# Attention result in two PSUM banks, tables and positions on other paths, and one more shared unit behind the loop, in a one-core kernel of an SSM layer with a mixture of experts

## Chip, cores and metric

One core of one Trainium2 chip. The metric is the device time of one execution in microseconds; the median of several runs is quoted, and one further execution was profiled. TensorE does matmuls, VectorE, ScalarE and GpSimd elementwise work, SyncE only issues DMAs here. Each engine runs its own program in order; waits are on semaphores.

## What is computed

For 8 batches of 256 tokens with 128 features, one adaptive-norm block:

```python
mod = (silu(c) @ wmod).reshape(8, 6, 1, 128)       # sa, ca, ga, sb, cb, gb; |ga|, |gb| clamped to >= 0.25
h = layernorm(x) * (1 + ca) + sa
x = x + ga * ssm(h)       # h_t = a_disc * h_{t-1} + B_disc @ u_t;  y_t = Re(C @ h_t), a complex diagonal
h = layernorm(x) * (1 + cb) + sb
x = x + gb * ffn(h)
# ffn: mean of 2 shared experts (128 -> 512 -> 128, exact gelu) on every token,
#      plus 8 experts of the same size, the top 2 of each token weighted by a softmax of their gate values
```

## The kernel before

**Front.** The engines walk 12 steps (`STEPS`), one batch of 256 tokens entering per step. Batch b is normalised (ScalarE `norm1`), turned (TensorE `turn1`), scaled (ScalarE `affine`) and projected (TensorE `project`, into bank psV). VectorE multiplies by a rotation into bank psU1 (the product, L777, whose end `pq_done` frees psV) and runs two real scans (L789, L797). GpSimd turns the scans back (`demodulate`, L388). TensorE's `read_out` multiplies with the gated C (GpSimd, `gated_C`, three buffers) into bank psA. VectorE adds x (L771, result in SBUF tile `x2`), takes statistics and, after GpSimd's power (`inverse_deviation`, L394), normalises (`normal2`, L806). TensorE turns that (`turn_normal`), ScalarE scales it twice, as fp16 and fp32 (`affine2`), and the difference of both (`low`, L399 on GpSimd or L813 on VectorE) is the low half of the expert input. Gates follow (`gate`, into bank psG). In VectorE's step n, `front(n, n - 2)` first waits for `read_out(n - 2)` and adds, then does the product of batch n, the normalise of batch n - 3, statistics, the scans.

**Dispatch.** As soon as `low(b)` is done, SyncE issues four transposing DMAs for batch b (L314), which build the rows to be scattered. Tokens are handled in four quarters (`PARTS`): VectorE picks two experts (`choose`), TensorE ranks (`rank`), VectorE computes positions (`place`) and weights, and GpSimd scatters the quarter's rows to DRAM, eight indirect DMAs a quarter (`dispatch`, L416). `SENT_AT` says how many of quarter 0 are put between GpSimd's front jobs. When all 32 have landed, SyncE fetches the tiles.

**Shared experts.** 32 units (one hidden chunk of 128 for 512 tokens): three fp16 matmuls up (`up`), a gelu on ScalarE, one fp32 matmul down (`down`). `UNITS_TO` puts the first 11 into the steps; units up to `BEFORE` = 27 run ahead of the routed loop, `BEHIND` = 5 after it. A finished group goes through ScalarE (`shared_out`), is turned back by TensorE (`shared_back`) and added to `x2` by VectorE (`shared_base`).

**Routed loop.** 39 tiles of 128 rows; VectorE copies the expert's weights, TensorE turns rows, first layer, second layer, ScalarE gelu and scaling, GpSimd scatters results to DRAM. Then the five units, SyncE loads the results back in six pieces, TensorE sums pairs, VectorE gates and adds, SyncE stores.

Of the kernel before, what the change touches and what calls it, by code (L numbers as in the profile page):

```python
# [26 lines left out]
P = 128  # L27
BATCH, SEQ, D = 8, 256, 128
T = BATCH * SEQ
NT = T // P  # L30
# [4 lines left out]
GT = 4  # L35
# [5 lines left out]
BEHIND = 5  # L41
# [10 lines left out]
UNROLL = 4  # L52

# [45 lines left out]
def program(nc, x, first, wmod, params, consts, rb, w1, w2, b2, lowrow, out):  # L99
# [3 lines left out]
    with ExitStack() as ctx:  # L103
# [20 lines left out]
        sb2 = sb("sb2", [P, 1])  # L124
        halfc, tanhc, scT = sb("halfc", [P, BATCH]), sb("tanhc", [P, BATCH]), sb("scT", [P, BATCH])
        ssm, nsin = sb("ssm", [P, 24]), sb("nsin", [P, 1])
# [6 lines left out]
        CTga = sb("CTga", [P, 3, D])  # L133
# [14 lines left out]
        pos_f, pos = sb("pos_f", [P, NT, TOPK]), sb("pos", [P, NT * TOPK], I32)  # L148
# [6 lines left out]
        hs, yT = sb("hs", [P, 4, H]), sb("yT", [P, GT * P])  # L155
# [16 lines left out]
        sharedY = [psY, psA]  # L172
# [23 lines left out]
        gd_first = sem("gd_first")  # L196
# [47 lines left out]

        def job_of(u):
            return next(j for j, (_, first, end) in enumerate(JOBS) if first <= u < end)

        def job_behind(u, lag):

            return next((j for j, (_, _, end) in enumerate(JOBS[:-2]) if end - 1 + lag == u), None)  # L250

        OUT_LAG, BACK_LAG = 2, 4
# [95 lines left out]
        def _(pool):  # L348
# [14 lines left out]
            pool.wait_ge(m2_done, 1)  # L363
            g.tensor_tensor(ssm[:, 10:12], ssm[:, 9:10].to_broadcast([P, 2]), half_pow[:, 0:2], ALU.pow).then_inc(mod_pow, 1)
# [10 lines left out]
            g.memset(empty[:, NUMBER:NUMBER + 1], SKIP).then_inc(const_done, 1)  # L375

# [25 lines left out]
            def gated_C(b):  # L402
                pool.wait_ge(s_mt[b], 16)
                pool.wait_ge(s_par, 16)
                if b >= 3:
                    pool.wait_ge(at_done, b - 2)
                g.tensor_tensor(CTga[:, b % 3, :], mtab[:, b, 0, :], p_("CT"), ALU.mult).then_inc(ctga_done, 1)
# [21 lines left out]
            for n in range(BATCH + 3):  # L429
# [6 lines left out]
                if n == 0:  # L436
                    gated_C(1)
                if n + 2 < BATCH:
                    gated_C(n + 2)
                if n in (1, 2):  # L440
                    shared_low(n - 1)
                if n in SENT_AT:
                    dispatch(0, range(*SENT_AT[n]))
            dispatch(0, range(SENT_AT[max(SENT_AT)][1], TOPK * QT))
# [30 lines left out]
        def _(act):  # L475
# [3 lines left out]
            act.wait_ge(s_first, 16)  # L479
            s.activation(tanhc[:], fst[:, FIRST["cT"]], ACT.Tanh, scale=0.5).then_inc(tanhc_done, 1)  # L480
# [31 lines left out]

            def gates(b):
                act.wait_ge(gate_done, b + 1)
                s.activation(G[:, TB * b:TB * b + TB, :], psG[:, GATES:GATES + TB * NE].rearrange("p (i e) -> p i e", e=NE),
                             ACT.Copy, scale=1.0 / WSCALE).then_inc(gate_copied, 1)
# [27 lines left out]
            def shared_out(j):  # L544
# [6 lines left out]
                if first % UNITS_G == 0:  # L551
                    s.activation(yT[:], sharedY[j % 2][:], ACT.Identity, bias=sb2[:, 0:1], scale=1.0 / NS).then_inc(yT_done, 1)
                else:
                    s.activation(yT[:], sharedY[j % 2][:], ACT.Copy, scale=1.0 / NS).then_inc(yT_done, 1)
# [11 lines left out]
            for e in range(NS):  # L566
                act.wait_ge(s_w[e], 32)
                s.activation(sw1h[:, e * H:e * H + H], w1_raw[:, e, :], ACT.Copy, scale=WSCALE)
                s.activation(w1_raw[:, e, :], w1_raw[:, e, :], ACT.Copy, scale=WSCALE).then_inc(swhi_done, 1)
            high_k = 0  # L570
            for n in range(STEPS):
                if n + 2 < BATCH:
                    affine(n + 2)
                if n + 3 < BATCH:
                    norm1(n + 3)
                if 0 <= n - 3 < BATCH:
                    affine2(n - 3)
# [5 lines left out]
                for u in units_of(n):  # L583
                    gelu(u)
                    if (j := job_behind(u, OUT_LAG)) is not None:
                        shared_out(j)
                if n in (6, 8, 10):
                    ratio((n - 6) // 2)
            for u in range(FRONT_UNITS, BEFORE):
# [5 lines left out]
                if (j := job_behind(u, OUT_LAG)) is not None:  # L595
# [44 lines left out]
        def _(dve):  # L640
# [124 lines left out]
            def front(b, r):  # L765
# [12 lines left out]
                if 0 <= r - 1 < BATCH:  # L778
                    normal2(r - 1)
                if rest:  # L780
                    dve.wait_ge(x2_done, r + 1)
                    for i in range(TB * r, TB * r + TB):
                        last = v.bn_stats(stats[:, i, :], x2[:, i, :])
                    seen = note(last)
                if scan:
                    dve.wait_ge(pq_done, b + 1)
                    if b >= 2:
                        dve.wait_ge(*turned_back(b - 2))
                    v.tensor_tensor_scan(gs[:, b % 2, 0, :], decay, pq[:, 0, :], 0.0, ALU.mult, ALU.add)  # L789
# [6 lines left out]
                if scan:  # L796
                    v.tensor_tensor_scan(gs[:, b % 2, 1, :], decay, pq[:, 1, :], 0.0, ALU.mult, ALU.add).then_inc(scan_done, 1)  # L797

            def normal2(b):
# [4 lines left out]
                for j in range(TB):  # L804
                    i = TB * b + j
                    last = ts(xh2[:, b % 2, j, :], x2[:, i, :], mv2[:, i, 0:1], rstd2[:, i:i + 1], ALU.subtract, ALU.mult)  # L806
# [479 lines left out]
```

## Time and profile before

| | |
|---|---|
| median of 3 runs | 194.59 us (194.57 to 195.54) |
| profiled execution | 195.78 us, span of its instructions 193.9 us |
| TensorE busy | 161.9 us (83%), mean granted clock 0.974 |
| VectorE busy | 133.0 us (69%) |
| ScalarE busy | 116.9 us (60%) |
| GpSimd busy | 114.1 us (59%) |

All times below are microseconds from the start of the profiled span. The 1.9 us between the profiled time and its span lie around the instructions. Busy shares are averages over stages with different limits, so the timeline and the chain of waits say more than this table.

### The profile page before, as it was taken

How to read it: one execution, taken by the hardware profiler on the slowest of the kernel's cores; microseconds unless marked ns; L12 is line 12 of the kernel's file. 1: busy time of each engine (PE TensorE's matmuls, PEld its weight loads, DVE VectorE, ACT ScalarE, POOL GpSimd, SP SyncE). 2: the span in 40 equal slices, each digit the busy share in tenths (PEclk: the TensorE clock that was granted, in tenths of full speed). 3: DMA queues.
4: the chain of work that ended last, by engine and by line, in shares of the span. 5: the costliest groups of instructions: out<-in, count | busy, mean ns of one | idle time of the engine just before them, and what ended most of it. 6: DMA issues, size and time to landing. Idle time of an engine off the chain costs nothing.

```text
span 193.9 us, 5147 instructions
## 1 busy us (share of the span) xinstructions
PE 161.9 (83%) x1357; PEld 123.5 (64%) x1357; DVE 133.0 (69%) x578; ACT 116.9 (60%) x311; POOL 114.1 (59%) x165
## 2 busy tenths in 40 slices
PE   0540788673998999999959999999999999999892
PEld 0420676552754545444428999999999999984351
DVE  2999979999948555975127777777768758620275
ACT  3156234864245778966624788888888888765200
POOL 1725376675585777877710367777777877774000
PEclk9999999999589999999996999999999999999999
DMA  6946993022233354433212222222232222000865
GB/s 187 338 178 186 277 396 114 14 47 54 43 81 85 96 101 94 110 97 98 68 53 57 60 70 75 71 77 68 69 83 57 74 72 69 16 30 18 258 224 158
DMA packets 28168, 20.96 MB, mean 108 GB/s; under 512 B 12126, under 2 KB 23658, under 8 KB 28154
## 3 DMA queue, kind: packets, MB, share of 16 engines
q1 hardware_dynamic: 25440, 15.80, 29.1%
q0 software_dynamic: 2272, 4.24, 7.2%
q10 hardware_dynamic: 442, 0.76, 1.2%
q8 instruction: 6, 0.10, 0.2%
q14 instruction: 8, 0.07, 0.1%
HBM read 12.80 MB, written 6.34 MB: 99 GB/s over the span
## 4 chain that ended last, share of the span: by engine, by line
PE 39%; SPq 18%; POOL 13%; DVE 12%; issue 8%; DMA 8%; POOLq 0%; DVEq 0%; ACT 0%
SPq L314 17%; PE psY L1218 10%; PE psG L1218 9%; POOL expert_rows L416 7%; DMA w_raw<-expert_results 3%; PE psU L1205 2%; PE psU L1204 2%; PE psU L1203 2%; POOL gd L388 2%; DVE stats L678 2%; DMA fst<-in_first 1%; POOL rstd L394 1%; PE psT L1203 1%; DMA expert_rows<-rows,pos 1%; PE psT L1189 1%
## 5 line engine op out<-in xcount | busy, mean ns | idle before, releaser
L461 POOL DMA_INDIRECT expert_results<-results,to_row x39 | 39.1, 1003 | 20.4 <-issue 9.1
L416 POOL DMA_INDIRECT expert_rows<-rows,pos x32 | 31.7, 992 | 9.6 <-issue 9.3
L541 ACT ACTIVATE hs<-psU,par 128x512 f32<-128x512 f32 x32 | 21.9, 686 | 12.3 <-PE psU L1100 12.2
L613 ACT ACTIVATE hs<-psU,b_now 128x128 f32<-128x128 f32 x80 | 22.9, 369 | 8.9 <-PE psU L1205 6.5
L970 DVE COPY gs<-w1hl 128x1024 f16 x39 | 17.3, 444 | 10.9 <-issue 10.9
L1218 PE MATMUL psY<-gd,hs 128*128 128x128 f32 x160 | 22.2, 282 | 0.0
L1112 PE MATMUL psY<-hs,w_raw 128*128 128x512 f32 x42 | 22.0, 614 | 0.0
L1218 PE MATMUL psG<-gd,hs 128*128 128x128 f32 x152 | 21.1, 282 | 0.0
L1218 PEld LDWEIGHTS psY<-gd,hs 128*128 128x128 f32 x160 | 19.4, 192 | 0.0
L1218 PEld LDWEIGHTS psG<-gd,hs 128*128 128x128 f32 x152 | 18.5, 192 | 0.0
L1049 PE MATMUL psV<-h1T,par 128*128 128x256 f32 x16 | 8.1, 599 | 11.7 <-DVE psU L777 10.9
L454 POOL COPY to_row<-tags 128x1 int32 (+1 forms) x39 | 13.5, 345 | 6.1 <-DVE tags L964 6.0
L980 DVE COPY gd<-w_raw 128x512 f32 x39 | 16.8, 431 | 0.2 <-issue 0.2
L1205 PE MATMUL psU<-xgT,gs 128*128 128x128 f16 x80 | 15.3, 227 | 0.0
L1204 PE MATMUL psU<-xgT,gs 128*128 128x128 f16 x80 | 15.3, 226 | 0.0
L1203 PE MATMUL psU<-xgT,gs 128*128 128x128 f16 x80 | 15.2, 226 | 0.0
L1058 PEld LDWEIGHTS psA<-CTga,gd 128*128 128x128 f32 x64 | 12.2, 270 | 2.6 <-issue 1.0
L501 ACT ACTIVATE h1T<-psT,saT,ca1T 128x256 f32<-128x256 f32 x8 | 4.5, 564 | 14.7 <-PE psT L1042 14.7
L613 ACT ACTIVATE hs<-psT,b_now 128x128 f32<-128x128 f32 x40 | 11.4, 369 | 3.1 <-PE psT L1205 3.1
L1098 PE MATMUL psU<-h2T,sw1h 128*128 128x512 f16 x32 | 12.3, 385 | 0.6 <-issue 0.5
L1058 PE MATMUL psA<-CTga,gd 128*128 128x128 f32 x64 | 12.4, 357 | 0.5 <-POOL gd L388 0.5
L1049 PEld LDWEIGHTS psV<-h1T,par 128*128 128x128 f32 x16 | 3.5, 271 | 14.4 <-issue 9.9
(239 smaller groups left out, 466.8 us busy)
## 6 DMA issues: line engine op xcount, KB each, us to landing
w_raw<-in_w SPq DMA_DIRECT2D x20, 256.0 KB, 6.1
xg<-expert_rows SPq DMA_DIRECT2D x39, 65.0 KB, 1.8
x_sb<-in_x SPq DMA_DIRECT2D x4, 256.0 KB, 4.8
mtab<-modulation SPq DMA_DIRECT2D x8, 128.0 KB, 3.2
w_raw<-expert_results SPq DMA_DIRECT2D x4, 256.0 KB, 6.0
w_raw<-expert_results SPq DMA_DIRECT2D x2, 512.0 KB, 5.6
expert_results<-results,to_row POOLq DMA_INDIRECT x39, 2.2
expert_rows<-empty SPq DMA_DIRECT2D x9, 65.0 KB, 1.9
```

The lines of the kernel that those rows point to most:

```text
L314: sp.dma_start_transpose(halves[:, i2, k, D * half:D * half + D], h2T[:, half, SEQ * b:SEQ * b + SEQ]).then_inc(s_rows[b // (BATCH // PART ...
L416: g.indirect_dma_start(rows_dram, bass.IndirectOffsetOnAxis(ap=pos[:, n:n + 1], axis=0), rows[:, n // TOPK, n % TOPK, 0:ROW], None).then_i ...
L461: g.indirect_dma_start(back_dram, bass.IndirectOffsetOnAxis(ap=to_row[:, n:n + 1], axis=0), yg[:, n, :], None, bounds_check=T * TOPK - 1, ...
L541: s.activation(hs[:, u % 4, :], hidden_of(u)[:], ACT.Gelu, bias=p_("b1")[:, r:r + 1], scale=1.0 / WSCALE).then_inc(act_done, 1)
L613: last = s.activation(hs[:, n, ch * P:ch * P + P], routedU[n][:, ch * P:ch * P + P], ACT.Gelu, bias=b1_now[:, n, ch:ch + 1], scale=1.0 / W ...
L970: v.tensor_copy(w1_now[:, n % 2, :], w1hl[:, bass.ds(e, 1), :]).then_inc(r_first, 1)
L1058: last = mm(psA[:, D * j:D * j + D], gd[:, b % 2, k, P * j:P * j + P], CTga[:, b % 3, :], start=k == 0, stop=k == 1)
L1112: mm(sharedY[j % 2][:], w2_raw[:, e, ch * P:ch * P + P], hs[:, u % 4, :], start=u == JOBS[j][1], stop=u == JOBS[j][2] - 1).then_inc(down_d ...
L1203: mm(o, high, xgT[:, n, 0, :], start=True, stop=False)
L1204: mm(o, high, xgT[:, n, 1, :], start=False, stop=False)
L1205: last = mm(o, low, xgT[:, n, 0, :], start=False, stop=True)
L1218: last = mm(o, hs[:, n, c128], w2_now[:, n % 2, c128], start=False, stop=ch == HC - 1)
```

## The change

- `read_out` writes psA and psG in turn (`outX`). VectorE adds x in place in the bank, takes statistics and normalises from there; ScalarE copies the result to `x2` afterwards (`keep_residual`, new). `read_out(b)` waits for the copy of batch b - 2 instead of the add of b - 1. Gates move from psG to psT1, with waits against `turn1`.
- `front` does the product (in step 2 also the scans) and the normalise ahead of the add; on TensorE `turn1` goes ahead of `read_out`, and `read_out(7)` goes behind the units of step 7. VectorE's work after step 7 is written out in a new order.
- `small_halves`: the high halves move to ScalarE. Expert numbers of quarter 0 and all positions go through PSUM. ScalarE runs a gelu on 8 columns ahead of the first tanh.
- GpSimd: the first power goes behind the memsets; all gated C get their own buffer and are made in steps 0 to 2; `low` of batch 4 goes to VectorE; `SENT_AT` changes.
- Units: 12 in the front steps, 26 ahead of the loop, 6 behind it. The turn-back and addition of the last group before the loop move from the loop's start to its end; `yT` gets two buffers, the shared sums the banks psY, psA, psY, psG, psY.

```diff
-BEHIND = 5
+BEHIND = 6
+GATED_AT = {0: (1, 2), 1: (3, 4), 2: (5, 6, 7)}
-SECOND_BANK_FROM = 9
-SENT_AT = {7: (0, 1), 8: (1, 4), 9: (4, 6), 10: (6, 7)}
-POOL_LOW_TO = 5
+SECOND_BANK_FROM = 8
+SENT_AT = {7: (0, 1), 8: (1, 3), 9: (3, 8)}
+POOL_LOW_TO = 4
-UNITS_TO = [0, 0, 0, 0, 0, 1, 2, 3, 5, 7, 9, 11]
+UNITS_TO = [0, 0, 0, 0, 0, 1, 3, 4, 6, 8, 10, 12]
...
+        sharedY = [psY, psA, psY, psG, psY]
+        outX = [psA, psG]
...
+            s.activation(warm[:], fst[:, FIRST["cT"]], ACT.Gelu)
             s.activation(tanhc[:], fst[:, FIRST["cT"]], ACT.Tanh, scale=0.5).then_inc(tanhc_done, 1)
...
+            def keep_residual(b):
+                act.wait_ge(xh2_done, b + 1)
+                s.activation(x2[:, TB * b:TB * b + TB, :], residual(b), ACT.Copy).then_inc(x2_done, 1)
...
             for n in range(STEPS):
+                if 0 <= n - 3 < BATCH:
+                    keep_residual(n - 3)
                 if n + 2 < BATCH:
                     affine(n + 2)
+                if 0 <= n - 3 < BATCH:
+                    affine2(n - 3)
                 if n + 3 < BATCH:
                     norm1(n + 3)
...
             def front(b, r, scaled=True):
-                if rest:
-                    dve.wait_ge(at_done, r + 1)
-                    tt(x2[:, i2, :], psA[:, 0:SEQ].rearrange("p (j d) -> p j d", d=D), x_sb[:, i2, :], ALU.add).then_inc(x2_done, 1)
                 if scan:
...
+                if scan and r == 0:
+                    both_scans(b, decay)
+                if scaled and 0 <= r - 1 < BATCH:
+                    normal2(r - 1)
+                if rest:
+                    dve.wait_ge(at_done, r + 1)
+                    tt(residual(r), residual(r), x_sb[:, i2, :], ALU.add).then_inc(added_done, 1)
...
             def small_halves():
+                dve.wait_ge(rwh_done, 1)
+                stt(rw_l[:], p_("rW"), WSCALE, rw_h[:], ALU.mult, ALU.subtract)
+                stt(rb_l[0:1, :], rb_sb[:], WSCALE, rb_h[0:1, :], ALU.mult, ALU.subtract)
+                stt(sb2[:], p_("sb2")[:, 0:1], 1.0, p_("sb2")[:, 1:2], ALU.mult, ALU.add).then_inc(rw_done, 1)
...
-            for n in range(STEPS):
+            for n in range(BATCH):
                 front(n, n - 2)
...
+                if n == 6:
+                    choose(0)
+            place(0)
+            weights(0)
+            front(BATCH, BATCH - 2)
+            low(4)
+            front(BATCH, BATCH - 1, scaled=False)
+            normal2(BATCH - 2)
+            low(5)
+            choose(1)
+            normal2(BATCH - 1)
+            low(6)
+            place(1)
+            weights(1)
+            low(7)
+            choose(2)
             place(PARTS - 2)
...
-                if isinstance(t, int) and t + k == 0:
-                    shared_base(len(JOBS) - 2)
...
+            shared_base(len(JOBS) - 2)
             for n, (start, end) in enumerate(PIECES):
...
             def read_out(b):
...
-                if b >= 1:
-                    pe.wait_ge(x2_done, b)
+                if b >= 2:
+                    pe.wait_ge(x2_done, b - 1)
...
             turn_rows(0, 0)
-            shared_back(len(JOBS) - 2)
             tile_steps(pe, routed)
             pe.wait_ge(r_act, TILES)
+            shared_back(len(JOBS) - 2)
```

## Rows read from the trace of the kernel before

**Rows 1.** The page's chain that ended last, shares of the span

```profile
PE 39%; SPq 18%; POOL 13%; DVE 12%; issue 8%; DMA 8%; POOLq 0%; DVEq 0%; ACT 0%
SPq L314 17%; PE psY L1218 10%; PE psG L1218 9%; POOL expert_rows L416 7%; DMA w_raw<-expert_results 3%; PE psU L1205 2%; PE psU L1204 2%; PE psU L1203 2%; POOL gd L388 2%; DVE stats L678 2%; DMA fst<-in_first 1%; POOL rstd L394 1%; PE psT L1203 1%; DMA expert_rows<-rows,pos 1%; PE psT L1189 1%
```

**Rows 2.** Timeline of GpSimd, 0 to 105: start, length, engine, line, operation

```profile
37.71 1.18 POOL L388 TENSOR_TENSOR gd<-gs,turn 128x512 f32<-128x512 f32 x1
...
61.12 0.72 POOL L394 TENSOR_TENSOR rstd<-ve,half_pow 128x2 f32<-128x2 f32 x1 [1.76 <-DVE ve L795]
62.04 1.04 POOL L416 DMA_INDIRECT expert_rows<-rows,pos  x1 [0.20 <-issue]
...
96.89 0.96 POOL L416 DMA_INDIRECT expert_rows<-rows,pos  x1 [0.30 <-issue]
```

**Rows 3.** SyncE's queue: the transposing DMAs in its timeline, and their landing

```profile
36.70 44.09 SPq L314 DMA_TRANSPOSE rows<-h2T  x32
...
DMA to landing us min/median/max: 2.3/2.4/4.3
```

**Rows 4.** Timeline of VectorE, 18 to 60

```profile
23.17 0.15 DVE L902 TENSOR_SCALAR par<-par 128x8 f32<-128x8 f32 x1
...
25.04 0.42 DVE L771 TENSOR_TENSOR x<-psA,x_sb 128x256 f32<-128x256 f32 x1
...
33.26 0.42 DVE L771 TENSOR_TENSOR x<-psA,x_sb 128x256 f32<-128x256 f32 x1 [0.17 <-PE psA L1058]
...
36.62 0.40 DVE L771 TENSOR_TENSOR x<-psA,x_sb 128x256 f32<-128x256 f32 x1
...
37.78 1.82 DVE L806 TENSOR_SCALAR xh<-x,mv,rstd 128x128 f32<-128x128 f32 x2 [0.16 <-POOL rstd L394]
...
45.37 0.35 DVE L819 MAX8 top<-G 128x8 f32<-128x8 f32 x4
...
47.70 0.42 DVE L771 TENSOR_TENSOR x<-psA,x_sb 128x256 f32<-128x256 f32 x1
...
51.76 0.78 DVE L842 CAST pos<-pos_f 128x8 int32<-128x8 f32 x1
```

**Rows 5.** Timeline of TensorE, 15 to 110: two `read_out`, the last `down`, the first second layer

```profile
27.20 1.91 PE L1058 MATMUL psA<-CTga,gd 128*128 128x128 f32 x8
...
43.08 1.05 PE L1058 MATMUL psA<-CTga,gd 128*128 128x128 f32 x8
...
98.73 1.02 PE L1112 MATMUL psA<-hs,w_raw 128*128 128x512 f32 x2
...
106.84 1.11 PE L1218 MATMUL psY<-gd,hs 128*128 128x128 f32 x8
```

**Rows 6.** Timeline of the tail, 168 to 195

```profile
182.74 0.60 ACT L554 ACTIVATE yT<-psY 128x512 f32<-128x512 f32 x1 [1.89 <-PE psY L1112]
...
184.17 1.12 PE L1246 MATMUL psV<-w_raw,cst 128*128 128x512 f32 x2
```

**Rows 7.** Timeline of ScalarE, 0 to 60

```profile
41.93 1.28 ACT L541 ACT_TABLE_LOAD   x1
...
44.86 0.56 ACT L510 ACTIVATE hT<-psT,sbT,cb1T 128x256 f32<-128x256 f32 x1
...
45.37 0.69 ACT L541 ACTIVATE hs<-psU,par 128x512 f32<-128x512 f32 x1
```

**Rows 8.** Timeline of the loop's start, VectorE and TensorE

```profile
103.85 0.74 DVE L884 TENSOR_TENSOR sh<-psT,mtab 128x256 f32<-128x256 f32 x2
104.63 0.69 DVE L891 TENSOR_TENSOR x<-x,sh 128x512 f32<-128x512 f32 x1
```

**Rows 9.** Chain of waits in order of time: start, length, what

```profile
99.88 1.93 DMA xg<-expert_rows
```

**Rows 10.** Busy time by stretch: length, then each engine's busy time (instructions), granted clock, DMA

```profile
22.00:26.00 4.00, 3.33 (x12) 2.77 (x12) 3.93 (x14) 0.92 (x3) 2.00 (x3) 1.00 1.03 383
...
48.80:51.50 2.70, 2.63 (x22) 2.60 (x23) 2.60 (x11) 0.00 (x0) 0.89 (x2) 0.50 0.25 49
```

More of the change, by code:

```diff
@@ L243, in turned_back, with residual, job_behind @@
             return (gd_first, b + 1) if b < DVE_TURNS else (gd_done, b + 1 - DVE_TURNS)
+        def residual(b):
+            return outX[b % 2][:, 0:SEQ].rearrange("p (j d) -> p j d", d=D)
         def job_of(u):
             return next(j for j, (_, first, end) in enumerate(JOBS) if first <= u < end)
-        def job_behind(u, lag):
-            return next((j for j, (_, _, end) in enumerate(JOBS[:-2]) if end - 1 + lag == u), None)
-        OUT_LAG, BACK_LAG = 2, 4
+        def job_behind(u, lags):
+            return next((j for j, (_, _, end) in enumerate(JOBS[:-2]) if end - 1 + lags[j] == u), None)
+        OUT_LAG, BACK_LAGS = 2, (4, 4, 3)
         def uses(t, k):
@@ L777, in front @@
                     tt(pq, psV[:, 0:SEQ].unsqueeze(1).to_broadcast([P, 2, SEQ]), rot[:], ALU.mult).then_inc(pq_done, 1)
-                if 0 <= r - 1 < BATCH:
+                if scan and r == 0:
+                    both_scans(b, decay)
+                if scaled and 0 <= r - 1 < BATCH:
                     normal2(r - 1)
                 if rest:
-                    dve.wait_ge(x2_done, r + 1)
-                    for i in range(TB * r, TB * r + TB):
-                        last = v.bn_stats(stats[:, i, :], x2[:, i, :])
-                    seen = note(last)
[L785 to L789, printed above, removed]
+                    dve.wait_ge(at_done, r + 1)
+                    tt(residual(r), residual(r), x_sb[:, i2, :], ALU.add).then_inc(added_done, 1)
+                if rest:
+                    dve.wait_ge(added_done, r + 1)
+                    for j in range(TB):
+                        last = v.bn_stats(stats[:, TB * r + j, :], residual(r)[:, j, :])
+                    seen = note(last)
+                if scan and r != 0:
+                    real_scan(b, decay)
                 if rest:
@@ L924, in _ @@
                     shift1(PARTS - 1)
-                if n == 7:
-                    place(0)
-                    weights(0)
-                if n == 10:
-                    place(1)
-                    weights(1)
-                if POOL_LOW_TO <= n - 3 < BATCH:
-                    low(n - 3)
                 if n == 1:
                     small_halves()
-                if n in (6, 8, 10):
-                    choose((n - 6) // 2)
+                if n == 6:
+                    choose(0)
[13 more added lines that the diff above has]
+            choose(2)
             place(PARTS - 2)
@@ L944, in _ @@
             tiles()
-            for e in range(4, NE - 1):
+            shared_base(0)
+            for e in range(4, NE):
                 weights_low(e)
-            shared_base(0)
-            weights_low(NE - 1)
             shared_base(1)
@@ L1071, in gate @@
                 pe.wait_ge(*low_of(b))
+                pe.wait_ge(h1T_done, min(b + 7, BATCH))
                 if b == 0:
@@ L1128, in unit @@
                     down(u - 2)
-                if (j := job_behind(u, BACK_LAG)) is not None and JOBS[j][1] >= first:
+                if (j := job_behind(u, BACK_LAGS)) is not None and JOBS[j][1] >= first:
                     shared_back(j)
@@ L1172, in _ @@
                     gate(n - 4)
+                for u in units_of(n):
+                    unit(u, 0, BEFORE)
+                if n == 7:
+                    read_out(BATCH - 1)
                 if n in (9, 11):
                     rank((n - 7) // 2)
-                for u in units_of(n):
-                    unit(u, 0, BEFORE)
             for u in range(FRONT_UNITS, BEFORE + 2):
```

114 lines of the change are left out of this document (62 added, 52 removed).

## The prediction

> **What bounds the kernel now.** I read the chain of waits first [rows 1]: TensorE carries 39% of the span, SyncE's queue 18% and GpSimd 13%. TensorE's share is the routed loop, one steady tile after another, and the change leaves it alone. SyncE's share is the transposing DMA of L314 and GpSimd's the scatter of L416: both lie ahead of the loop, one after the other. So the question is what starts these two and when the last scatter ends.
>
> GpSimd's timeline [rows 2] answers for the scatter. Its last front job, `inverse_deviation(7)`, ends at 61.84; from 62.04 to 97.85 it issues 28 of the 32 scatters with nothing between them, 1.28 us each. It is not waiting for rows, it is late. SyncE [rows 3] starts transposing at 36.70, when `low(0)` has ended, and needs 44.09 us for its 32 pieces; the last lands 2.4 us after its issue, near 82. From there the eight scatters of the last quarter would need 10.2 us: the transposes alone would allow an end at 92.2, if they start where they start now.
>
> The front itself is read on VectorE [rows 4]. A step in which nothing disturbs it takes 3.36 us (L771 at 33.26 to L771 at 36.62). Others are longer: the normalising pair L806 takes 1.82 us at 37.78, right over GpSimd's product at 37.71 [rows 2], `choose(0)` takes 2.33 us (45.37 to 47.70), the one cast L842 0.78 us, and the eight small instructions of `small_halves` 1.87 us (23.17 to 25.04). Also `front` begins with the add that waits for `read_out`, and the product which frees TensorE's bank for the next projection stands behind it.
>
> After the scatter, fixed lags follow: 97.85 to the first second-layer matmul at 106.84 is 8.99 us [rows 5]. TensorE's shared units end at 99.75 [rows 5], so little else hides behind a scatter that ends earlier. At the tail, ScalarE's copy of the five last units ends at 183.34, and the first sum starts at 184.17 [rows 6].
>
> **The change, part by part.**
>
> *Tables.* `small_halves` keeps three instructions and a cast on VectorE, at 0.07 to 0.15 us apart some 0.35: 1.5 us less, and step 2 starts at 23.17 + 0.35 = 23.5. Two casts go to ScalarE after its weight casts, under VectorE's setup. The 1.28 us table load at 41.93 [rows 7] moves to the start, where ScalarE waits for its first operands. The power of `ssm` behind GpSimd's memsets: nothing, because the memsets fit into GpSimd's wait for VectorE; without that cover, under a microsecond.
>
> *Order in a step.* The product goes ahead of the add, so projection n+1 no longer waits for `read_out`; with two banks `read_out` no longer waits for the add just before it. I take VectorE's undisturbed step as the pitch, 3.36, plus 0.2 for semaphore hops, for steps 2 to 7: 6 x 3.56 = 21.3.
>
> *What the steps read.* The trace has no normalise, statistics or in-place add on PSUM. Below: the 256-column add that reads PSUM, 0.40 (L771 at 36.62), so no dearer than now. Above: a pair that costs 0.2 more than the step allows, 1.2 over six steps. I take no surcharge, as L771 is the nearest row. For the cover of the 1.82: an operand in PSUM, if blocking stays, costs about 1.2 in a step, in up to three steps. The Trainium skill (SBUF — State Buffer, Who interferes with whom) calls this a lock on a pair of ports that VectorE's two-port modes and GpSimd share, the later one waiting for the whole instruction; the 1.82 agrees. It also speaks against the change (VectorE: DVE Perf Modes, Why PSUM operands drop a tier): with a PSUM operand fp32 goes at one element per cycle instead of two. By its 0.96 GHz that is an estimated 0.13 us a pair, 0.8 over six steps, and the total below would be 188.7 instead of 187.9.
>
> *Choice and places.* `choose(0)` without its two blocked operations: 2.33 - 0.6 = 1.7 (above: 2.3, below: 1.6). `place(0)` without the 0.78 cast: 0.8.
>
> So positions 0 stand at 23.5 + 21.3 + 1.7 + 0.8 = 47.3, where L842 ended at 52.54 before. GpSimd then does one scatter, deviation 6 (0.7), two scatters: 47.7 + 3 x 1.28 + 0.7 = 52.2. Deviation 7 needs `read_out(7)`, which needs ScalarE's copy of residual 5, behind gelu 3: about 51; add, statistics and sum bring it to 52.4, and it ends at 53.3. From there 29 scatters: 35.81 + 1.28 = 37.1, end at 90.4. **Term 1: 90.4 - 97.85 = -7.4.**
>
> *Does what feeds the scatter keep up?* `low(0)` comes after `turn_normal(0)`, which comes after `read_out(2)`: by the same steps it ends at 32.5 to 33.5 instead of 36.7. Then the last transpose has landed by 78.8, and the last quarter's turn on GpSimd comes at 53.3 + 21 x 1.28 = 80.2, 1.4 us later. Positions 1 must stand at 53.3 + 5 x 1.28 = 59.7; I count 59.3, since rank 1 sits behind the units of step 9. This is the thinnest place.
>
> *Waits added.* `keep_residual` stands at the head of ScalarE's step and waits for the normalise; behind it are both affines, the next norm, the gates and the gelus, and for these wait projection, `low` and the units. Per step from one copy to the next: copy 0.56, `read_out` 1.05, two affines 1.0, one gelu 0.69 [rows 5, 7], and for turn, gates and hops an estimated 0.7: 4.0. VectorE's 3.56 is a little shorter, but each add has 0.4 to 2 us in hand from the bank pair, so I add nothing; above: 0.5 a step for five steps, +2.5. Gate 0 waits for the affine of batch 6, turn 7 for gate copy 0: both about done. `shared_back(0)` waits for the last gate copy, `down(24)` for the last low weights, the second layer's tile 1 for the shared result: all done microseconds earlier. The four later `low` on VectorE are 0.4 us each where VectorE waited for ScalarE. Gated tables all early on GpSimd: 0.46 each, in its waits.
>
> *Loop start.* `shared_back(3)` and `shared_base(3)` leave the start. VectorE's 0.74 + 0.69 at 103.85 to 105.32 [rows 8] stood ahead of tile 2. But TensorE, idle for longer ahead of the loop, may run its first layers at the lower clock: between -1.4 and 0. **Term 2: -0.5.**
>
> *Before the loop.* One unit fewer ahead of it (1.5 us: L1112's last pair ends at 99.75 now). With the front over some 7 us earlier, TensorE ends near 91.3, while the first rows, 3.96 us behind the last scatter now [rows 9], arrive at 94.4: 3 us of cover.
>
> *Tail.* The sixth unit adds 1.5 us to TensorE after the loop; the copy would end at 184.85, the turn-back 0.65 later, and the sums, which stand behind it in TensorE's queue, start at 185.4 instead of 184.17 [rows 6]. VectorE's last products follow them without a gap. `shared_back(3)` runs while the last result is copied, `shared_base(3)` while VectorE waits for data. Between +0.9 and +1.5. **Term 3: +1.2.**
>
> Sum: -7.4 - 0.5 + 1.2 = -6.7. The profiled execution took 195.78 (span 193.9 and 1.9 around): 189.1. The median of the runs is 1.19 lower: 187.9.
>
> **The rivals.**
>
> *ScalarE's queue sets the step.* For it: 4.0 against 3.56, and a copy at its head that waits for VectorE. It costs 2.5 to 4: deviation 7 near 57, scatter end near 94, 191.0. Against it: what the bank pair leaves in hand.
>
> *TensorE's units end last before the loop.* If the faster front leaves TensorE waiting or at the lower clock, its units end at 94 to 97 instead of 91.3. The first tile then starts up to 2.5 later: 190.0. Against: TensorE was busy nearly throughout once past the front.
>
> *More than the sum.* The clock comes up early, no slip at the thin places and the whole 1.4 at the loop start: 185.5.
>
> *Slower.* One mechanism: TensorE stays at the lower clock through the front. `read_out` takes 1.91 at 27.20 and 1.05 at 43.08 [rows 5]. The granted clock reads 1.00 at 22 to 26, but the length is the one near 0.50 at 48.8 to 51.5 [rows 10]. With TensorE's pieces twice as long, the cycle through ScalarE (where the gelu then waits for its unit too) is some 5.4 us in steps 4 to 7 instead of 3.56: 7.4 later in all, the scatters end at 97.8, term 2 gives nothing and term 3 remains: 195.8. It decides from 5.2 us a cycle, where term 1 has shrunk to the 0.7 that the other two cost. Against it: with the add's wait gone TensorE has fewer gaps than when it came up before.
>
> *Nothing changes in the end.* The scatter's start moves by only 1 or 2 us, and the tail's 1.2 eats it: 194.
>
> **How the numbers follow.** Forecast 0.57, ScalarE's queue 0.17, TensorE before the loop 0.07, more than the sum 0.08, slower 0.06, no net change 0.05. About 0.5% (1 us) is what a measurement of this kernel can tell from no change. So faster 0.57 + 0.17 + 0.07 + 0.08 = 0.89, same 0.05, slower 0.06. The forecast's own range is 186.7 to 189.9 (the surcharge on the steps and terms 2 and 3 at their bounds); to take in the three cases beside it, and leave out the last two, the range is 185.0 to 191.8.
>
> **What would show it.** Right: `low(0)` ending at 32 to 34; the last front job of GpSimd at 53 and scatters gapless from there to about 90; the normalising pair never above 0.8; TensorE idle for 2 to 4 us ahead of the first tile; the first sum right behind the turn-back of the last shared result, not behind its data. Wrong: gaps between scatters near 59 (positions 1 late) or 80 (transposes late), the copy of the residual starting more than 4.5 us apart in steps 4 to 7, or `read_out` still at 1.9 beyond 35.

## The result, and the profile after

The changed kernel takes 192.80 us (median of 4 runs, 192.59 to 193.38), the kernel before 194.91 (4 runs, 194.57 to 195.54): a ratio of 0.9893, 95% interval 0.9855 to 0.9931. It is faster by 2.1 us, not by 6.7, and lies above the range of 185.0 to 191.8. In a later comparison with more runs the medians were 192.45 and 194.74 and the ratio 0.9964 (0.9925 to 1.0003); the kernel before alone spread from 191.4 to 197.4 there, and only its executions within 1.5% of the fastest enter a ratio, which is why the two ratios differ. By the second ratio the gain cannot be told from none.

The profiled execution took 193.38 (span 191.5), against 195.78 (span 193.9). The three terms are read from it. Before, the last scatter ended at 97.85 [rows 2] and the last second layer began here:

```profile
173.10 1.11 PE L1218 MATMUL psY<-gd,hs 128*128 128x128 f32 x8
```

After, the timeline of GpSimd (start, length, engine, line, operation, idle time before it):

```profile
23.27 1.19 POOL L394 TENSOR_TENSOR gd<-gs,turn 128x512 f32<-128x512 f32 x1 [3.11 <-DVE gs L787]
...
43.23 1.18 POOL L394 TENSOR_TENSOR gd<-gs,turn 128x512 f32<-128x512 f32 x1
...
48.93 1.23 POOL L394 TENSOR_TENSOR gd<-gs,turn 128x512 f32<-128x512 f32 x1
51.23 1.19 POOL L420 DMA_INDIRECT expert_rows<-rows,pos  x1 [1.07 <-DVE rows L907]
...
55.90 0.73 POOL L400 TENSOR_TENSOR rstd<-ve,half_pow 128x2 f32<-128x2 f32 x1
56.82 1.03 POOL L420 DMA_INDIRECT expert_rows<-rows,pos  x1 [0.19 <-issue]
...
92.98 0.96 POOL L420 DMA_INDIRECT expert_rows<-rows,pos  x1 [0.30 <-issue]
```

and of TensorE, from its last shared unit ahead of the loop to the tail:

```profile
91.04 1.02 PE L1145 MATMUL psG<-hs,w_raw 128*128 128x512 f32 x2
97.87 0.39 PE L1226 MATMUL psT<-ident,xg 128*128 128x128 f16 x2 [5.80 <-DMA xg<-expert_rows]
...
102.99 1.46 PE L1257 MATMUL psY<-gd,hs 128*128 128x128 f32 x8
...
169.59 1.11 PE L1257 MATMUL psY<-gd,hs 128*128 128x128 f32 x8
...
181.86 1.02 PE L1285 MATMUL psV<-w_raw,cst 128*128 128x512 f32 x2
```

The scatters end at 93.94, 3.91 earlier (forecast 7.4). The last second layer begins 3.51 earlier (173.10 to 169.59), so 0.40 was lost on the way through the loop's start (forecast: 0.5 won). From there to the end of the span it is 21.9 instead of 20.8: 1.1 lost, against 1.2 forecast; the first sum starts at 181.86, 12.3 behind the last second layer, where it was 11.1 before [rows 6]. Together -2.4, which is the difference of the spans. All three are measured against this one execution of the kernel before; the first experiment below holds them against another.

Term 1 missed by 3.5, and it was lost ahead of the first scatter: it comes at 51.23 where 47.7 was forecast. From deviation 7's end (55.90 + 0.73 = 56.63) to the last scatter are 37.3, for which 37.1 was forecast. VectorE has no idle time above 0.2 from 18.5 to 50.2. Its timeline:

```profile
23.31 1.20 DVE L936 CAST rows<-cst 128x32 int32<-128x32 f32 x1
24.42 0.68 DVE L802 TENSOR_TENSOR psU<-psV,rot 128x512 f32<-128x512 f32 x1
...
28.54 0.73 DVE L833 TENSOR_SCALAR xh<-psA,mv,rstd 128x128 f32<-128x128 f32 x2 [0.19 <-POOL rstd L400]
...
30.97 0.68 DVE L787 TENSOR_TENSOR_SCAN gs<-ssm,psU 128x256 f32<-128x256 f32 x1
31.75 0.70 DVE L802 TENSOR_TENSOR psU<-psV,rot 128x512 f32<-128x512 f32 x1
...
33.00 0.42 DVE L809 TENSOR_TENSOR psA<-psA,x_sb 128x256 f32<-128x256 f32 x1
33.45 0.49 DVE L813 BATCH_NORM_STATS2 stats<-psA 128x6 f32<-128x128 f32 x2
...
35.57 0.70 DVE L802 TENSOR_TENSOR psU<-psV,rot 128x512 f32<-128x512 f32 x1
...
44.52 0.57 DVE L855 TENSOR_TENSOR picked<-pick 128x32 bf16<-128x32 f32 x1
...
49.50 0.69 DVE L906 TENSOR_SCALAR rows<-wgt 128x4 f32<-128x4 f32 x1
```

Step 2 starts at 24.42 (forecast 23.5), because the one cast left in `small_halves` takes 1.20 right over GpSimd's product at 23.27. A step is 3.82 (31.75 to 35.57; forecast 3.56). `choose(0)` holds a blocked add (L855, 0.57, over the product at 43.23), and the first weights another (L906, 0.69, over 48.93). The normalising pair is 0.72 in every step, never more: that edit did what it was to do [rows 4].

### The profile page after: what moved, and what is told of

It is laid out like the page before. It is cut to its first block, busy times and chain, and to the rows that moved or that the text cites. A ratio compares the mean times of both kernels' runs of the same rounds, so it can differ in the third digit from the quotient of the medians.

```text
span 191.5 us, 5153 instructions
## 1 busy us (share of the span) xinstructions
PE 157.3 (82%) x1357; PEld 119.7 (63%) x1357; DVE 132.2 (69%) x574; ACT 117.9 (62%) x322; POOL 112.9 (59%) x164
## 4 chain that ended last, share of the span: by engine, by line
PE 49%; DVE 18%; issue 10%; POOL 9%; SPq 7%; DMA 4%; ACT 1%; DVEq 0%; POOLq 0%
PE psY L1257 10%; PE psG L1257 9%; POOL expert_rows L420 7%; SPq L320 7%; PE psY L1145 4%; PE psU L1240 3%; PE psU L1241 3%; PE psU L1242 3%; DVE xh L833 2%; DVE gs L787 2%; DVE gs L784 2%; DMA fst<-in_first 1%; PE psA L1226 1%; DVE stats L693 1%; PE psT L1242 1%
## 5 line engine op out<-in xcount | busy, mean ns | idle before, releaser
L1257 PEld LDWEIGHTS psG<-gd,hs 128*128 128x128 f32 x152 | 18.5, 192 | 0.0
L1079 PE MATMUL psV<-h1T,par 128*128 128x256 f32 x16 | 6.9, 523 | 12.5 <-DVE psU L802 11.7
L1241 PE MATMUL psU<-xgT,gs 128*128 128x128 f16 x80 | 15.5, 228 | 0.0
L1242 PE MATMUL psU<-xgT,gs 128*128 128x128 f16 x80 | 15.5, 228 | 0.0
L1240 PE MATMUL psU<-xgT,gs 128*128 128x128 f16 x80 | 15.5, 228 | 0.0
L991 DVE COPY xgT<-psT 128x256 f16<-128x256 f16 x20 | 5.8, 291 | 11.2 <-PE psT L1226 10.7
L1129 PE MATMUL psU<-h2T,sw1h 128*128 128x512 f16 x32 | 12.1, 379 | 1.0 <-ACT hs L547 0.9
L1079 PEld LDWEIGHTS psV<-h1T,par 128*128 128x128 f32 x16 | 3.0, 234 | 14.6 <-issue 13.0
L1131 PE MATMUL psU<-h2T,sw1l 128*128 128x512 f16 x32 | 12.1, 379 | 0.0
L1130 PE MATMUL psU<-h2T,sw1h 128*128 128x512 f16 x32 | 12.1, 379 | 0.0
```

What stands on the lines that cost most here:

```text
L1240: mm(o, high, xgT[:, n, 0, :], start=True, stop=False)
L1241: mm(o, high, xgT[:, n, 1, :], start=False, stop=False)
L1242: last = mm(o, low, xgT[:, n, 0, :], start=False, stop=True)
L1257: last = mm(o, hs[:, n, c128], w2_now[:, n % 2, c128], start=False, stop=ch == HC - 1)
```

## The experiments

Times are medians; the changed kernel's is 192.45 from `e6_after_again`. The runs come from three chips, on which the kernel before has medians of 194.3 to 194.7; where less than 1 us is in question I read the profiled rows.

**The kernel before and the changed one, profiled again.** No edit.

> The kernel before, unchanged, profiled a second time. In the profile shown ahead of the prediction the granted clock of TensorE is 0.50 from 48.1 to 54.9 and again from 102.9 to 106.2. Theory C (some of what the change won is the lower clock in the front, which this kernel shows in some executions): in an execution whose granted clock stays at 1.00 between 40 and 60 the last scatter ends 1 to 4 us earlier than 97.85 and the time is near 192. Rival V (the front is VectorE's program alone, TensorE's clock has no part in it): the last scatter ends at 97.8 whatever the clock, and the time stays at 194 to 196.

> The changed kernel, unchanged, beside the others of this call. In its profile TensorE's granted clock is 1.00 through the front and 0.50 from 96.9 to 103.4, at the loop's start. Both theories: the last scatter ends at 93.9 and the time is near 192.8; where the stretch at 0.50 at the loop's start is shorter than 6.5 us, the time is shorter by about half the difference.

The second profile of the kernel before took 193.53, 2.25 less than the first. TensorE's `read_out`, GpSimd and VectorE in it:

```profile
26.87 1.05 PE L1058 MATMUL psA<-CTga,gd 128*128 128x128 f32 x8
```

```profile
51.17 1.19 POOL L416 DMA_INDIRECT expert_rows<-rows,pos  x1 [0.28 <-issue]
...
58.65 0.72 POOL L394 TENSOR_TENSOR rstd<-ve,half_pow 128x2 f32<-128x2 f32 x1 [1.76 <-DVE ve L795]
...
94.43 0.96 POOL L416 DMA_INDIRECT expert_rows<-rows,pos  x1 [0.30 <-issue]
```

```profile
32.08 0.69 DVE L777 TENSOR_TENSOR psU<-psV,rot 128x512 f32<-128x512 f32 x1
...
35.67 0.69 DVE L777 TENSOR_TENSOR psU<-psV,rot 128x512 f32<-128x512 f32 x1
```

`read_out` is short from its second time on (1.05), where in the first profile it was still 1.91 at 27.20 [rows 5] and VectorE waited 1.19 for it; the scatters end at 95.39 instead of 97.85. The granted clock was low in a stretch of the front in this execution too (mean 0.58 from 45 to 49), so theory C as I wrote it (no such stretch, then 1 to 4 earlier) did not get its test; what differs ahead of that stretch is the length of `read_out`. Rival V, that the end stands at 97.8, fell. The lesson is larger: against this execution the change moves the *first* scatter not at all (51.17 to 51.23). It wins 1.5 behind it, because the wait of 1.76 for deviation 7 is gone. A step before was 3.59 here (32.08 to 35.67, with a pair of 0.85 in it) and 3.36 with a pair of 0.59 [rows 4], so the changed step of 3.82 is the longer one. Against this execution, whose last second layer begins at 170.45 and whose span is 191.7, the three terms are -1.5, +0.6 and +0.7: next to nothing is left of the gain. `e6_after_again` repeats the first profile of the changed kernel (last scatter's end 94.03, profiled 193.43).

**The cast out of the port's way** (191.94).

```diff
             def small_halves():
...
-                v.tensor_copy(rows[:, :, :, NUMBER], c_("row").rearrange("p (i k) -> p i k", k=TOPK))
...
                 if n == 0:
                     shift1(PARTS - 1)
+                    dve.wait_ge(s_cst, 16)
+                    v.tensor_copy(rows[:, :, :, NUMBER], c_("row").rearrange("p (i k) -> p i k", k=TOPK))
```

> The changed kernel with one instruction moved: the cast of the row numbers (1.20 us at 23.31, right over GpSimd's product at 23.27) goes to the end of step 0, where GpSimd is idle. Nothing else differs. Theory V: the cast takes about 0.2 there, step 2 starts at 23.4 instead of 24.42, every later step and the scatters come 1.0 earlier, last scatter's end at 92.9, time 191.8 against 192.8. Rival S (ScalarE's queue, with the residual's copy at its head, sets the step): step 2 starts earlier, but the waits of VectorE return it within a step or two; scatters end at 93.9 and the time stays at 192.8.

```profile
21.26 0.19 DVE L948 CAST rows<-cst 128x32 int32<-128x32 f32 x1
...
23.46 0.68 DVE L802 TENSOR_TENSOR psU<-psV,rot 128x512 f32<-128x512 f32 x1
```

The same cast takes 0.19 where GpSimd rests. Step 2 starts at 23.46, as the prediction had it, 0.96 earlier; the first scatter comes at 50.49, 0.74 earlier, and the last ends at 93.17, 0.77 earlier. Theory V holds, rival S does not: only 0.2 was given back, all of it in step 2, whose add now stands right behind the first `read_out` (it ends at 25.52, the add starts at 25.55).

**The order that covers the semaphores** (191.04).

```diff
-                if scaled and 0 <= r - 1 < BATCH:
-                    normal2(r - 1)
                 if rest:
                     dve.wait_ge(at_done, r + 1)
                     tt(residual(r), residual(r), x_sb[:, i2, :], ALU.add).then_inc(added_done, 1)
+                if scaled and 0 <= r - 1 < BATCH:
+                    normal2(r - 1)
...
-                    step(last)
-                    v.tensor_reduce(ve2[:, i2], mv2[:, i2, 1:3], AX, ALU.add).then_inc(ve2_done, 1)
+                    seen = note(last)
                 if scan and r != 0:
                     imaginary_scan(b, decay)
+                if rest:
+                    dve.wait_ge(dve_done, seen)
+                    v.tensor_reduce(ve2[:, i2], mv2[:, i2, 1:3], AX, ALU.add).then_inc(ve2_done, 1)
```

> The changed kernel with VectorE's step reordered so that no instruction stands right behind the one whose semaphore it waits for: product, add, normalise, statistics, real scan, aggregate, imaginary scan, sum of the variance, where it was product, normalise, add, statistics, real scan, aggregate, sum, imaginary scan. The same instructions, none fewer. Theory V: the gaps add to statistics, aggregate to sum, and imaginary scan to product close, 0.1 to 0.3 a step together; over steps 3 to 7 and the tail of the front the first scatter comes 0.8 to 1.6 earlier, the scatters end at 92.3 to 93.1, time 191.2 to 192.0. Rival S (ScalarE's queue sets the step): the copies of the residual stay 3.8 us apart, VectorE shows idle time ahead of the add, and the time stays at 192.8 or rises, since the normalise that the copy waits for comes 0.45 later in the step.

```profile
30.33 0.66 DVE L787 TENSOR_TENSOR_SCAN gs<-ssm,psU 128x256 f32<-128x256 f32 x1
30.90 0.13 DVE L826 TENSOR_REDUCE ve<-mv 128x2 f32<-128x4 f32 x1
31.09 0.70 DVE L802 TENSOR_TENSOR psU<-psV,rot 128x512 f32<-128x512 f32 x1
...
34.55 0.70 DVE L802 TENSOR_TENSOR psU<-psV,rot 128x512 f32<-128x512 f32 x1
...
48.11 1.16 DVE L909 TENSOR_SCALAR rows<-wgt 128x4 f32<-128x4 f32 x1
```

The step falls from 3.82 to 3.46 with the same instructions: the product now starts 0.76 behind the scan's start with a sum between them, where it started 0.78 behind it with nothing between (30.97 to 31.75 above). The first scatter comes 1.00 earlier, the last ends at 92.13, 1.81 earlier; 0.6 of that is not the order's, as no scatter behind deviation 7 is lengthened in this execution. It would be more, but the block by GpSimd moved on: the second weight now takes 1.16, where in the changed kernel the first took 0.69, and behind the add in `choose(0)` another small one takes 0.68 (L902) that took 0.15.

**The normalise from SBUF again** (197.08). ScalarE's copy of the last two residuals moves by a step, so that nothing waits in a circle.

```diff
             def keep_residual(b):
-                act.wait_ge(xh2_done, b + 1)
+                act.wait_ge(ve2_done, b + 1)
...
             def normal2(b):
...
+                dve.wait_ge(x2_done, b + 1)
...
-                    last = ts(xh2[:, b % 2, j, :], residual(b)[:, j, :], mv2[:, i, 0:1], rstd2[:, i:i + 1], ALU.subtract, ALU.mult)
+                    last = ts(xh2[:, b % 2, j, :], x2[:, i, :], mv2[:, i, 0:1], rstd2[:, i:i + 1], ALU.subtract, ALU.mult)
```

> The changed kernel with one part undone: the normalise reads the residual from ScalarE's copy in SBUF again, and ScalarE copies it as soon as its statistics are summed, ahead of the normalise; add and statistics stay in PSUM. Theory V with the lock (an operand in PSUM keeps the pair from being held up by GpSimd, and costs 0.13 a pair for that): pairs are 0.59 where GpSimd rests and 0.8 to 1.8 where it runs, 0.88 on average as in the second profile of the kernel before, so the eight pairs cost 1 to 2 more than the 0.72 each of the changed kernel, and the time is 193.3 to 195. Rival P (PSUM only slows the pairs; what holds VectorE up lies elsewhere): pairs of 0.59 throughout, the first scatter 0.8 earlier, 191.7.

```profile
29.11 1.03 DVE L838 TENSOR_SCALAR xh<-x,mv,rstd 128x128 f32<-128x128 f32 x2 [0.78 <-ACT x L517]
...
33.27 1.28 DVE L838 TENSOR_SCALAR xh<-x,mv,rstd 128x128 f32<-128x128 f32 x2
...
38.20 1.89 DVE L838 TENSOR_SCALAR xh<-x,mv,rstd 128x128 f32<-128x128 f32 x2 [0.46 <-ACT x L517]
...
43.72 1.05 DVE L838 TENSOR_SCALAR xh<-x,mv,rstd 128x128 f32<-128x128 f32 x2 [0.45 <-ACT x L517]
...
54.20 0.59 DVE L838 TENSOR_SCALAR xh<-x,mv,rstd 128x128 f32<-128x128 f32 x2
```

The long pairs are back. The first six (0.60 for the fifth) take 6.44 instead of 4.32 in the changed kernel (+2.1), and the waits for ScalarE's copy, which this experiment adds, another 1.5; the first scatter comes 4.0 later (55.26), the time is 4.6 longer (3.3 between the profiled executions), more than expected. Part of that is not the blocking: in this execution the granted clock fell to 0.50 in the front (36 to 40), and ScalarE, whose copy VectorE waits for, waits up to 1.6 for TensorE there. Three of the four long pairs (29.11, 33.27, 43.72) stand outside that stretch. Rival P fell: PSUM in this place saves 2 us of blocking, though each unblocked pair is 0.13 dearer (0.72 against 0.59).

**A longer queue of ScalarE** (192.79).

```diff
                 s.activation(x2[:, TB * b:TB * b + TB, :], residual(b), ACT.Copy).then_inc(x2_done, 1)
+                act.wait_ge(x2_done, b + 1)
+                s.activation(spare[:], x2[:, TB * b:TB * b + TB, :].rearrange("p j d -> p (j d)"), ACT.Copy)
```

> The changed kernel with one more copy of 256 columns (about 0.4 us) in ScalarE's queue in each step, right behind the copy of the residual and ahead of both affines. Theory V (VectorE's unbroken program sets the front): ScalarE waits up to 1.5 us a step for TensorE's turn, the copy goes into that wait, the step of VectorE stays at 3.8, the first scatter stays within 0.5 of 51.23 and the time within 0.6 of 192.5. Rival S (ScalarE's queue sets the step): each step from 3 to 8 grows by 0.4 to 0.5, the first scatter comes 2 to 2.5 later and the time is 194.5 to 195.5.

```profile
29.68 0.42 ACT L519 ACTIVATE spare<-x 128x256 f32<-128x256 f32 x1
...
31.18 0.56 ACT L510 ACTIVATE h2T<-psT,sbT,cb1T 128x256 f16<-128x256 f32 x1 [0.63 <-PE psT L1099]
```

Even with the additional 0.42 ScalarE still waits 0.63 for TensorE behind it. VectorE's products stand where they stood to 0.05 and the first scatter comes at 51.19. Rival S, the largest rival of the prediction, fell.

**TensorE kept busy ahead of the loop** (191.35).

```diff
+            pe.wait_ge(pos_done, PARTS)
+            for _ in range(24):
+                mm(psV[:], sw1h[:, 0:P], h2T[:, 0, 0:GT * P], start=True, stop=True)
             turn_rows(0, 0)
```

> The changed kernel with 24 additional matrix multiplies of 512 columns on TensorE between the last shared unit and the first tile; their result goes to a bank that the loop overwrites and no one reads it. TensorE is idle there for 5.80 us, they take some 5.2. Theory C (the loop's start loses what it loses because the clock falls after that idle time): the granted clock stays at 1.00, the first-layer matmuls are 0.055 apart instead of 0.107, the first second-layer group takes 1.1 instead of 1.46, and the steady loop comes 1.5 to 2.5 earlier: 190.5 to 191.3 against 192.8. Rival D (the loop's start is set by what VectorE copies and ScalarE turns for the first tiles): the clock stays up but the first second-layer group starts where it did, and the time is within 0.4 of 192.8.

A stretch of the changed kernel (length, busy time of each engine with its instructions, granted clock, DMA share, GB/s), then the same stretch of this one and its timeline:

```profile
98.00:101.00 3.00, 2.91 (x27) 2.49 (x26) 1.88 (x11) 0.85 (x4) 0.36 (x2) 0.50 0.27 66
```

```profile
98.00:101.00 3.00, 2.38 (x38) 2.02 (x37) 2.24 (x13) 1.38 (x5) 0.49 (x2) 1.00 0.29 70
```

```profile
97.82 0.28 PE L1226 MATMUL psT<-ident,xg 128*128 128x128 f16 x2 [0.76 <-DMA xg<-expert_rows]
...
101.40 1.11 PE L1257 MATMUL psY<-gd,hs 128*128 128x128 f32 x8
```

The rows arrive at the same time, but the clock is at its upper level of 2.4 GHz instead of 1.2, TensorE does 38 matmuls instead of 27 in the same stretch, and the first second layer comes 1.6 earlier. The time falls by 1.1 (191.35), and by 2.0 between the profiled executions. Theory C holds. Nothing reads what these multiplies write; the clock is their only use. The kernel before has such a stretch too (0.50 from 102.9 to 106.2), so the 1.6 is not all the change's own loss.

**Fewer units behind the loop**: five (192.04), and in a second kernel four (194.51).

```diff
-BEHIND = 6
+BEHIND = 5
```

> The changed kernel with five shared units behind the loop again instead of six, all else as changed. In its trace TensorE is idle for 5.80 us ahead of the first tile, and the tail from the last layer of the loop to the end is 1.09 longer than before. Theory V (VectorE's program in the front sets the first scatter, and the scatters set the loop's start): the unit goes into TensorE's idle time, the scatters end where they did (93.9), the idle time falls to about 4.3, and the tail gives back 1.1: 191.7 against 192.8. If the lower clock at the loop's start comes from that idle time, up to 0.4 more. Rival B (what TensorE has to do ahead of the loop sets its start): the loop starts up to 1.5 later and the time stays between 192.8 and 193.2.

> The changed kernel with four shared units behind the loop instead of six. Theory V: two units' worth of tail comes back, 2.2, and TensorE still waits some 2.8 us for the first rows: 190.6. If the 0.9 that the loop's start lost (0.4 later where 0.5 earlier was forecast) is due to TensorE's idle time and the lower clock after it, some of that comes back too: down to 189.9, and the first second-layer matmul takes 1.1 instead of 1.46. Rival B (TensorE's work ahead of the loop sets its start): the first tile starts later by most of 3 us, 192.8 or more.

The sums of the tail, with five and then with four:

```profile
182.54 1.13 PE L1285 MATMUL psT<-w_raw,cst 128*128 128x512 f32 x2 [0.61 <-DMA w_raw<-expert_results]
```

```profile
180.71 1.31 PE L1285 MATMUL psV<-w_raw,cst 128*128 128x512 f32 x2 [2.08 <-DMA w_raw<-expert_results]
181.81 1.92 PE L1286 MATMUL psV<-w_raw,cst 128*128 128x512 f32 x2
```

Ahead of the loop nothing is delayed (last second layer at 169.19 and 169.22, against 169.59), so rival B's reason falls in both. With five, the tail gives back 0.5 of its 1.1, and then a sum waits for its data. With four, TensorE waits 2.08 for the data, the granted clock drops to 0.50 from 181.5 to 184.5, and a pair of sums that takes 1.02 takes up to 1.92: 2.1 slower than six, where I expected 2.2 faster. About half of that wait was not forecast and nothing ties it to the units: the last scatter of results landed 3.3 after its issue instead of 2.1, and the loads of the results were issued 6.3 behind the last second layer, where it is 5.2 with five and with six. Still, my theory of the tail was too simple: the units behind the loop also keep TensorE at work until its data is there.

**Together.** The cast, the order, the two weight instructions in step 7 while GpSimd rests, and the additional multiplies: 12 with six units behind (190.39), 24 with six (189.67), 16 with five (187.58).

```diff
             def front(b, r, scaled=True):
...
                     seen = note(last)
+                if b == BATCH - 1:
+                    weights(0)
...
             place(0)
-            weights(0)
```

> Three edits of VectorE's program together and the busy TensorE: the cast of the row numbers in step 0, the order that covers the semaphores, the two instructions of the first weights in step 7 while GpSimd is idle (after the order alone the second of them took 1.16 us over GpSimd's product), and 12 additional multiplies ahead of the first tile. Six shared units stay behind the loop. Theory V with C: the first scatter, at 50.23 with the order alone, comes at 48.7 to 49.3 (0.7 from the cast; the weights' 1.0 only as far as GpSimd's own product ends in time), the scatters end near 90.8, and with the clock up the loop starts 1.5 earlier than that alone gives: 188.0 to 189.5. Rival B (something else than VectorE sets the front once this much is taken off: the transposes, or TensorE's units, which end at 91.4): the scatters show gaps or TensorE has no idle time left, and the time stays above 190.5.

> The three edits of VectorE's program (cast in step 0, covered order, first weights in step 7) with 24 additional multiplies instead of 12 ahead of the first tile; six shared units behind the loop. With 12 of them TensorE was idle for 3.24 us behind them, and the granted clock fell to 0.50 from 95.5 to 98.9. Theory V with C: scatters end near 92.0 as with 12 (or 91.4 where no scatter is lengthened), the clock stays at 1.00 and the first second-layer group starts at 98.9 instead of 100.05: 189.0 to 189.5. Rival D (what lies ahead of the first second-layer group is not TensorE's): it stays at 100.05 and the time at 190.4.

> The same three edits with five shared units behind the loop instead of six and 16 additional multiplies, so that TensorE has the same work ahead of the first tile. Theory V with C: as with six behind up to the last layer of the loop; behind it one unit less, of which about 0.5 comes back before the sums wait for their data (five behind alone ended 0.5 to 0.8 earlier): 188.4 to 189.0. Rival B (the unit ahead of the loop, with its ScalarE and VectorE work, delays the first tile): no better than with six.

The last of them, its scatters, the loop's start, and the sum in the tail that waited with five units alone:

```profile
48.86 1.19 POOL L420 DMA_INDIRECT expert_rows<-rows,pos  x1 [0.18 <-issue]
...
90.67 0.95 POOL L420 DMA_INDIRECT expert_rows<-rows,pos  x1 [0.30 <-issue]
```

```profile
95.51 0.29 PE L1229 MATMUL psT<-ident,xg 128*128 128x128 f16 x2 [1.07 <-DMA xg<-expert_rows]
99.08 1.11 PE L1260 MATMUL psY<-gd,hs 128*128 128x128 f32 x8
...
177.80 1.02 PE L1291 MATMUL psT<-w_raw,cst 128*128 128x512 f32 x2
```

The first scatter comes at 49.35, 49.72 and 48.86. With 12 multiplies 3.24 of idle time stayed, the clock fell (0.50 from 95.5 to 98.5), and the time is 0.9 above what I expected; with 24 and 16 the clock stayed at 1.00. The time with 24 is 0.2 above what I expected, that with 16 and five units 0.8 below it. With 24 the first second layer came at 99.89, not at 98.9: in that execution the second `read_out` was still long (1.81), which delayed step 3 by 0.9 against the version with 16, and the rows arrived later. With 16 and five units no sum waited for its data: from the last second layer to the end are 20.5, against 22.0 with 24 and six, so there the unit's whole 1.5 came back. Why the data was in time here and not with five units alone stays open. Five units with the rest is the fastest version, 187.58: 0.9793 of the kernel before (0.9740 to 0.9845), and 4.9 below the changed kernel.

## Why the prediction was wrong

**The step that failed** is Term 1's front: "I take VectorE's undisturbed step as the pitch, 3.36, plus 0.2", with the start of step 2 at 23.5, `choose(0)` at 1.7 and `place(0)` at 0.8. By the rows: step 2 +0.9 (24.42), steps 2 to 7 +0.9 (22.2 for 21.3, where 6 x 3.56 is 21.4), choice +0.4 (43.00 to 45.09), places and weights +0.7 (48.70 to 50.26, against 0.8), and from the weights to the first scatter 1.0 where I had 0.4. That is 3.5, the whole miss of term 1. Two errors stand behind the first four. The fifth is a misread row: I took the 0.38 for which GpSimd stood idle before its first scatter, but behind the end of the weights that scatter came 0.97 later in the kernel before too (52.68 to 53.65):

```profile
52.52 0.16 DVE L878 TENSOR_SCALAR rows<-wgt 128x4 f32<-128x4 f32 x1
```

```profile
53.65 1.19 POOL L416 DMA_INDIRECT expert_rows<-rows,pos  x1 [0.38 <-issue]
```

First, I took blocking as a property of the instruction and struck out the blocked one. It belongs to the place: another instruction of VectorE that stands over GpSimd's product is blocked instead. With the cast L905 gone, the cast L936 took 1.20 in its stead, though it had been 0.18 before, and `e3_early_cast` and `e4_covered_order` show it move again. What freed the normalise was its operand in PSUM, shown by `e10_from_sbuf`. The Trainium skill (SBUF — State Buffer, Who interferes with whom) lists casts, `tensor_scalar` and two inputs from SBUF among what can contend with GpSimd; the rows of L936, L906 and L855 agree with it one by one, and I had used it for the normalise alone.

Second, the new order put dependent instructions next to each other: the statistics behind the add, and the product behind the scan whose semaphore it waits for. From start to start it is 0.45 behind the add (33.00 to 33.45 above) and 0.78 behind the scan; in the kernel before it was 0.32 and 0.59 to an instruction that did not depend on them (the add stands at 36.62 [rows 4]). That is 0.32 a step.

```profile
36.03 0.68 DVE L797 TENSOR_TENSOR_SCAN gs<-ssm,psU 128x256 f32<-128x256 f32 x1
...
36.94 0.69 DVE L777 TENSOR_TENSOR psU<-psV,rot 128x512 f32<-128x512 f32 x1
```

`e4_covered_order` takes back 0.36, as it also parts aggregate and sum, which stood together before as well. The pair from PSUM takes 0.72 instead of 0.59, another 0.13. Step 3.82 is 3.36 with these two; my 0.2 for semaphore hops covered less than half. By the Trainium skill (VectorE: DVE Perf Modes, Why PSUM operands drop a tier) an operand in PSUM keeps fp32 at one element per cycle; the 0.13 that I had estimated from it and left out of the sum agrees with the rows.

With these edits together (`e12_best_five`) the first scatter came at 48.86, which is 2.4 of the 3.5; the choice still held two blocked instructions there (0.52 and 0.68).

The baseline was also not as firm as I took it: the first profile of the kernel before had lost 2.5 ahead of its first scatter (53.65, against 51.17 in the second), and 2.5 of the 3.9 that term 1 won are this.

Of the rivals, the one of no net change came nearest: the scatters' start moved by 2.4 against the first profile and not at all against the second, and the tail took 1.1 and 0.7 of it. It had named no mechanism in VectorE's program.

**Right in term 1**: `low(0)` ended at 33.6 (32.5 to 33.5 forecast, just outside), the transposes and positions 1 were in time, nothing stood between the scatters but deviation 7, and 29 of them took 37.1 (56.82 to 93.94). ScalarE's queue did not set the step. TensorE's `read_out` was short (1.06 from 25.97 on) and its clock at 1.00 through the front, so the slower rival did not come about.

**Term 2** had the wrong sign: +0.4, outside its bounds of -1.4 to 0. I named the cause and capped it. TensorE's units ended at 92.1 (forecast 91.3), but the rows came at 97.9 instead of 94.4; idle for 5.8, not 3, TensorE did its first layers at the lower clock. Without that the loop's start comes 1.6 earlier (`e7_kept_busy`), which would have made the term -1.2. What moving the turn-back out of the loop's start is worth by itself was not tried.

**Term 3** held (+1.1 for +1.2) against the first profile; against the second, where a sum waits 0.43 for its data, it is +0.7. How much of it comes back without the unit depends on when the data lands: 0.5 in `e1_five_behind`, where a sum then waits 0.61, and the whole 1.5 in `e12_best_five`, where none waits.

## What to carry to other kernels

GpSimd can block an instruction of VectorE that stands over its own. When such a one is removed, look for the next one that would be blocked in its place, and move work to where GpSimd rests or give it an operand in PSUM. In an engine's hand-written order, an instruction between a producer and its consumer was worth about a tenth of a microsecond each time here (0.36 a step for three of them), so count what a reordering uncovers. Work moved from ahead of a wait to behind it is not free when the wait grows: TensorE can come out of it at the lower clock.

## What the hardware showed that I had not expected

The second `read_out` takes 1.05 or 1.91 in the two profiles of the kernel before, and from 1.06 to 1.81 in those of the changed kernel and its variants; where the cast is moved and the order covered, step 3 moves by up to 0.9 with it. The granted clock reads 1.00 over all of them, so what makes it long stays open. The granted clock fell after idle times of 1.9 to 5.9 us ahead of the loop, stayed up after 0.7 to 1.1 there, and fell after a wait of 2.1 in the tail. Some scatters take 1.2 to 1.5 instead of 0.96: four or so in most executions of the changed kernel and its variants, nearly none in `e4_covered_order`; over 32 of them that is up to 0.9. Why was not tried.
